# Biases of two output projections and of the feed-forward: from matmuls with a row of ones to GpSimd adds

## The diff under test

GpSimd adds the bias, spread over 128 partitions by a DMA, to the residual in SBUF (X for the two output projections, XN for the feed-forward) before VectorE adds the matmul result to it. The matmuls with a row of ones go. VectorE waits for the GpSimd add of a chunk before it reads that chunk in an output projection, and for all four before the feed-forward's loop; GpSimd's adds to XN wait for the transposes that read it. In the first output projection GpSimd's adds stand ahead of the memsets with which it begins the stage.

```diff
@@ -588,6 +588,8 @@
                 self.project.dve(eng)
 
             def pool(self, eng):
+                if self.output is not None:
+                    self.output.add_bias(eng)
                 self.project.set_values(eng)
                 if self.norm is not None:
                     self.norm.pool(eng)
@@ -1138,6 +1140,17 @@
                 self.w = self.weights[f"o{i}"]
                 self.turn = Turn([(attended[:, t], P) for t in range(NT)], self.turned, name="out_turn")
                 self.projected, self.added = sem("out_projected"), sem("out_added")
+                self.bias_rows = take(D) if bias is not None else None
+                self.bias_landed, self.bias_added = sem("out_bias_landed"), sem("out_bias_added")
+
+            def add_bias(self, eng):
+                if self.bias is None:
+                    return
+                eng.wait_ge(self.bias_landed, 16)
+                for c in range(NT // SPB):
+                    part = self.residual[:, c * SPB:(c + 1) * SPB, :]
+                    eng.tensor_tensor(part, part, self.bias_rows.unsqueeze(1).to_broadcast([P, SPB, D]),
+                                      ALU.add).then_inc(self.bias_added, 1)
 
             def pe(self, eng):
                 self.turn.pe(eng)
@@ -1150,9 +1163,7 @@
                         t, dst = 2 * n + h, PS[:, 2 + n % 4, h * D:(h + 1) * D]
                         for k in range(KH):
                             last = eng.matmul(dst, self.turned[:, k, t * P:(t + 1) * P], self.w[:, k, :],
-                                              start=(k == 0), stop=(k == KH - 1 and self.bias is None))
-                        if self.bias is not None:
-                            last = eng.matmul(dst, ones[0:1, :], self.bias, start=False, stop=True)
+                                              start=(k == 0), stop=(k == KH - 1))
                     last.then_inc(self.projected, 1)
 
             def act(self, eng):
@@ -1161,6 +1172,8 @@
             def dve(self, eng, norm):
 
                 for n in range(NT // 2):
+                    if self.bias is not None and n % 2 == 0:
+                        eng.wait_ge(self.bias_added, n // 2 + 1)
                     eng.wait_ge(self.projected, n + 1)
                     for h in range(2):
                         t = 2 * n + h
@@ -1175,6 +1188,8 @@
                     norm.tick(eng, t)
 
             def sp(self, eng):
+                if self.bias is not None:
+                    eng.dma_start(self.bias_rows, self.bias.to_broadcast([P, D])).then_inc(self.bias_landed, 16)
                 self.weights.sp(eng)
 
         class ExpertRows:
@@ -1627,6 +1642,8 @@
                 self.w1, self.w2 = take(KH, F1), take(self.FT, D)
                 self.b1 = take(self.FT)
                 self.affine = take(2, D)
+                self.b2_rows = take(D)
+                self.b2_landed, self.b2_added = sem("ffn_b2_landed"), sem("ffn_b2_added")
                 self.hidden = [take(self.FT, QB) for _ in range(2)]
 
                 self.y = [take(SPB, D) for _ in range(2)]
@@ -1648,6 +1665,8 @@
             def sp(self, eng):
                 self.output.sp(eng)
                 eng.dma_start(self.w1, a["w1"].rearrange("(k p) f -> p k f", p=P)).then_inc(self.loaded, 16)
+                eng.dma_start(self.b2_rows, a["rows"][ROW["b2"]:ROW["b2"] + 1, :].to_broadcast([P, D])
+                              ).then_inc(self.b2_landed, 16)
                 eng.dma_start(self.w2, a["w2"].rearrange("(t p) d -> p t d", p=P)).then_inc(self.loaded, 16)
                 eng.dma_start(self.b1, a["b1"]).then_inc(self.loaded, 16)
                 eng.dma_start(self.affine, a["affine"].rearrange("p (r d) -> p r d", r=2)).then_inc(self.loaded, 16)
@@ -1660,7 +1679,15 @@
                     eng.wait_ge(self.stored[x], 16 * (NB // 2 + 1))
 
             def pool(self, eng):
+                self.output.add_bias(eng)
                 self.norm.pool(eng)
+                eng.wait_ge(self.b2_landed, 16)
+                for c in range(NT // SPB):
+
+                    eng.wait_ge(self.turn.turned, KH * (c + 1))
+                    part = XN[:, c * SPB:(c + 1) * SPB, :]
+                    eng.tensor_tensor(part, part, self.b2_rows.unsqueeze(1).to_broadcast([P, SPB, D]),
+                                      ALU.add).then_inc(self.b2_added, 1)
                 with eng.Fori(0, NB // 2) as it:
                     for x in range(2):
                         eng.wait_ge(self.spread, it * 2 + (x + 1))
@@ -1683,9 +1710,8 @@
                         for h in range(2):
                             s, dst = 2 * half + h, PS[:, 4 + half, h * D:(h + 1) * D]
                             for f in range(self.FT):
-                                eng.matmul(dst, self.hidden[x][:, f, s * P:(s + 1) * P], self.w2[:, f, :],
-                                           start=(f == 0), stop=False)
-                            last = eng.matmul(dst, ones[0:1, :], rows[:, ROW["b2"], :], start=False, stop=True)
+                                last = eng.matmul(dst, self.hidden[x][:, f, s * P:(s + 1) * P], self.w2[:, f, :],
+                                                  start=(f == 0), stop=(f == self.FT - 1))
                         last.then_inc(self.mixed, 1)
 
                 with eng.Fori(0, NB // 2) as it:
@@ -1733,6 +1759,7 @@
 
             def dve(self, eng):
                 self.output.dve(eng, self.norm)
+                eng.wait_ge(self.b2_added, NT // SPB)
                 eng.sem_inc(self.added, 2)
                 for x in range(2):
                     eng.sem_inc(self.stored[x], 16)
@@ -1774,9 +1801,9 @@
 
         experts = Experts()
         attentions = [Attention(0, True, False), Attention(1, False, True), Attention(2, True, True)]
-        outputs = [Output(0, attentions[0].attended, X[:], X[:], rows[:, ROW["o0"], :]),
+        outputs = [Output(0, attentions[0].attended, X[:], X[:], a["rows"][ROW["o0"]:ROW["o0"] + 1, :]),
                    Output(1, attentions[1].attended, XN[:], XN[:], None),
-                   Output(2, attentions[2].attended, X[:], X[:], rows[:, ROW["o2"], :])]
+                   Output(2, attentions[2].attended, X[:], X[:], a["rows"][ROW["o2"]:ROW["o2"] + 1, :])]
         stages = [Setup(), Context(),
                   Prepare(0, attentions[0]), attentions[0],
                   Prepare(1, attentions[1], outputs[0]), attentions[1],
```

## What the kernel has to compute

```python
def _L0_xattn_ref(queries, keys, values, ...):
    ...
    return merged @ w_o.T + b_o

def _L1_xattn_ref(x, mem, Wq, Wkv, Wout, bout):
    ...
    return out @ Wout + bout

def _L1_ffn_ref(tgt, ...):
    ...
    h = jax.nn.relu(jnp.einsum('bsd,edf->besf', tgt, w1) + b1[None, :, None, :])
    eo = jnp.einsum('besf,efd->besd', h, w2) + b2[None, :, None, :]
    ...                                # only expert 0 has weight
    x = tgt + tgt2
    mean = jnp.mean(x, axis=-1, keepdims=True)
    var = jnp.mean(jnp.square(x - mean), axis=-1, keepdims=True)
    return (x - mean) * jax.lax.rsqrt(var + LN_EPS) * gamma + beta

x = x + _L0_xattn_ref(_layernorm(x), ctx_1024, ctx_1024, ...)
x = x + _L0_ffn_ref(_layernorm(x), ...)
x = x + _L1_xattn_ref(_layernorm(x), ctx_1024, ...)
x = x + _L1_ffn_ref(_layernorm(x), ...)
```

## The kernel as it stood

| | us |
|---|---|
| time, median of 3 | 3153.24 (3147.49 to 3155.53) |
| time of the profiled execution | 3157.73 |
| its span in the profile | 3156.0 |
| TensorE matmul busy | 2847.4 (90%) |
| VectorE busy | 1998.3 (63%) |
| ScalarE busy | 1667.5 (53%) |
| GpSimd busy | 339.9 (11%) |

### Profiler output for the unedited kernel

One profiled execution on the slowest core, in us unless ns is written; L12 is line 12 of the kernel. 1 busy time (PEld: TensorE's weight loads), 2 busy tenths in 40 slices (PEclk: granted clock), 3 DMA queues, 4 the chain that ended last, 5 costly groups with the idle time before them and its releaser, 6 DMA issues. The chain is left out here.

```text
span 3156.0 us, 45152 instructions
## 1 busy us (share of the span) xinstructions
PE 2847.4 (90%) x16446; PEld 1292.7 (41%) x16447; DVE 1998.3 (63%) x3663; ACT 1667.5 (53%) x3631; POOL 339.9 (11%) x508
## 2 busy tenths in 40 slices
PE   7799999998949999954999846999999999999997
PEld 4233333333523444342666522333343334333354
DVE  4598888872458888441222245888888888886123
ACT  3267777776215676820222121666777777778621
POOL 2200000001511111113000052000000000000000
PEclk9789999999969999967999966899999999999999
DMA  7600201001360220053100159000310220000100
GB/s 238 154 6 11 42 18 30 11 2 47 119 106 11 50 50 17 1 188 105 33 30 30 37 140 180 11 6 6 46 31 6 31 41 11 6 1 1 34 7 20
DMA packets 135965, 151.33 MB, mean 48 GB/s; under 512 B 16144, under 2 KB 115033, under 8 KB 135516
## 3 DMA queue, kind: packets, MB, share of 16 engines
q1 hardware_dynamic: 132700, 140.39, 18.1%
q0 software_dynamic: 3072, 8.39, 0.8%
HBM read 95.91 MB, written 52.24 MB: 47 GB/s over the span
## 5 line engine op out<-in xcount | busy, mean ns | idle before, releaser
L944 DVE TENSOR_REDUCE arena<-PS 128x1 f32<-128x512 f32 (+3 forms) x2784 | 1647.2, 662 | 308.4 <-PE PS L846 306.9
L918 ACT ACTIVATE arena<-PS 128x512 f32<-128x512 f32 (+4 forms) x2944 | 1400.3, 625 | 632.0 <-PE PS L863 631.2
L846 PE MATMUL PS<-arena 96*128 96x512 bf16 (+7 forms) x3824 | 990.1, 331 | 85.1 <-DMA arena<-k_parts_own 54.1
L863 PE MATMUL PS<-arena 99*128 99x512 bf16 (+4 forms) x2944 | 945.9, 372 | 14.8 <-DMA arena<-arena 8.3
L882 PE MATMUL PS<-arena 128*32 128x512 f32 (+4 forms) x5888 | 664.3, 570 | 0.7 <-ACT arena L918 0.4
L846 PEld LDWEIGHTS PS<-arena 96*128 96x128 bf16 x3824 | 332.4, 99 | 611.1 <-DVE arena L944 207.1
L863 PEld LDWEIGHTS PS<-arena 99*128 99x128 bf16 (+1 forms) x2944 | 277.0, 99 | 413.3 <-ACT arena L918 112.9
L882 PEld LDWEIGHTS PS<-arena 128*32 128x32 f32 (+1 forms) x5888 | 155.1, 109 | 307.6 <-issue 220.1
L1439 ACT ACTIVATE arena<-PS 128x352 f32<-128x352 f32 x78 | 36.2, 464 | 330.0 <-PE PS L1382 330.0
L1382 PE MATMUL PS<-arena 128*128 x624 | 203.3, 469 | 2.5 <-DVE arena L1569 2.5
L1029 POOL TENSOR_SCALAR_AFFINE_SELECT arena<-arena 128x512 f32<-128x512 f32 x128 | 81.3, 636 | 880.8 <-ACT arena L918 879.4
(11 more groups left out here) (142 smaller groups left out, 1575.8 us busy)
## 6 DMA issues: line engine op xcount, KB each, us to landing
arena<-q_parts SPq DMA_DIRECT2D x288, 64.0 KB, 2.4
arena<-k_parts_own SPq DMA_DIRECT2D x48, 256.0 KB, 9.4
arena<-k_parts_ctx SPq DMA_DIRECT2D x48, 200.1 KB, 12.3
q_parts<-arena SPq DMA_DIRECT2D x24, 384.0 KB, 2.5
v_own<-arena SPq DMA_DIRECT2D x32, 256.0 KB, 2.8
arena<-v_own SPq DMA_DIRECT2D x8, 1024.0 KB
v_ctx<-arena SPq DMA_DIRECT2D x24, 256.0 KB, 3.2
arena<-v_ctx SPq DMA_DIRECT2D x8, 768.0 KB
```

Of the source, the lines that this page charges most:

```text
L846: last = eng.matmul(PS[:, bank, at:at + w], lhs, rhs, start=(x == 0), stop=(x == len(todo) - 1))
L863: eng.matmul(PS[0:r, bank, q0:QB], self.k[par][0:SCORE_ROWS, j, k0:k0 + r], self.q[b][0:SCORE_ROWS, j, q0:QB], start=True, stop=True).then ...
L918: eng.activation(self.probs[count % self.DEEP][0:r, j, q0:QB], PS[0:r, bank, q0:QB], ACT.Exp, scale=SCALE).then_inc(self.probs_ready, 1)
L944: eng.tensor_reduce(self.peaks[n % 2][:, G * s + j:G * s + j + heads, c], PS[:, bank, 0:self.width(self.pieces[n % NB][k])].rearrange("p ( ...
```

## Timing with the edit

Run time went down by 0.94%.

The changed kernel takes 3123.73 us (median of 4 runs, 3120.84 to 3124.87) against 3154.30 us before (median of 4 with one more run of it): 30.6 us less, ratio 0.9906 with a 95% interval of 0.9889 to 0.9923. The profiled execution took 3120.84 us, its span is 3118.6 us. TensorE's matmuls were busy for 2806.4 us instead of 2847.4, GpSimd for 368.6 instead of 339.9.

A forecast was written before the change was run, and what follows sets the result against it. TensorE was taken to bound the projections with a bias and the feed-forward; savings of 20.6 + 12.5 us less 2 us for GpSimd adds gave 31 us, hence 3121 us, between 3111 and 3135 us.

The forecast's parts named there:

- The two projections run like the one without a bias: Output projections with a bias: first add to last pair of adds 13.3 us instead of 23.6, saving together 20.6 us.
- one small VectorE operation more in each of four chunks: Normalization in the two output projections with a bias: about 0.2 us per chunk on top of 12.5 us.
- One tile of the feed-forward costs 0.78 us less: Feed-forward, TensorE the limit: a 128-token tile falls from 4.28 to 3.5 us, 12.5 us for 16 tiles.
- A GpSimd add takes about 3.2 us and runs from 3 us after the stage begins: Bias adds of 128x1024 in a projection: four take 13 us, each chunk should be ready before its VectorE add.
- 1 us of loss per projection: Output projections with a bias: allowance for later chunks whose GpSimd add may come close to VectorE's add.
- The forecast's strongest way to a slower end: Both projections: GpSimd adds of some 10 us, VectorE loses about 20 us in each, near 3162 us; no separate chance given.

## Looking back

### Why the prediction was right

The forecast was 3121 us (3111 to 3135), from a sum of 20.6 us (the two projections) + 12.5 us (the feed-forward) - 2 us (loss by the GpSimd adds) = 31 us saved; measured were 3123.73 us, 30.6 us less than before. The main cause is the one forecast: the bias matmuls with a row of ones stood on TensorE's path in three places, and taking them out gives that time back, while the GpSimd adds that replace them lie mostly beside the path. In the profiled executions the stage with the first projection is 11.26 us shorter, the way from the start of the last stage (the second projection with a bias, then the feed-forward) to the feed-forward's first matmul 10.59 us, the feed-forward 10.97 us. With the change in the projections alone the kernel took 3135.95 us (ratio 0.9933), with the change in the feed-forward alone 3145.58 us (0.9966), both against 3154.65 us for the kernel before, run beside them; within the noise they make up the whole.

That the sum came so close is partly luck, for two errors nearly cancel. With the bias matmuls gone and no GpSimd add in their place (this kernel leaves the biases out) the three stretches are 12.26, 12.18 and 12.97 us shorter: 37.4 us, where the forecast had 33.1 us. The adds then cost 4.6 us of it, where the forecast had 2 us, and for another reason than the one given.

Point by point:

- *The two projections run like the one without a bias, 12.5 us from the first add to the last pair, plus 0.8 us for one small VectorE operation more in each of four chunks: 13.3 us instead of 23.6 us.* The measured 13.84 and 13.61 us are near, but not for that reason. Without the GpSimd adds the loop took 12.60 us in both projections: the small operation cost next to nothing, because VectorE still waited for TensorE there (0.46 and 0.53 us before the later sums of a chunk). What lengthened it to 13.6 and 13.8 us is the delay by the GpSimd adds, told below, which the forecast counted apart. Reading a neighbouring loop of the same kernel that lacks the disputed part was better than subtracting the bias records, whose busy time overlaps. Left out was that the bias matmuls of two tiles ahead of the first add go as well: VectorE's first add came 2.12 us after the projection's first matmul with weights instead of some 3.5 us, so 1.4 us more were saved in each.
- *One tile of the feed-forward costs 0.78 us less, 12.5 us in all.* The mechanism is right, the size slightly too small: a tile took 3.46 us instead of 4.28, 0.82 us less, 13.1 us for 16 tiles. The stretch from the first matmul to the end shrank by only 10.97 us. With the adds put behind the last transpose it shrank by 12.98 us (141.73 to 128.75); the missing 2 us were lost to TensorE's clock at the start of the stretch, granted at 0.50 (1.2 GHz) for the first 3.9 us, where it had been full (2.4 GHz) in the kernel before. The windows of the kernel before and of the changed one (us, busy us and records of PE, PEld, DVE, ACT and POOL, then the granted clock, the DMA share and GB/s):

```profile
3014.27:3018.20 3.93, 3.93 (x9) 1.81 (x10) 0.00 (x0) 0.88 (x2) 0.00 (x0) 1.00 0.00 0
...
2987.80:2991.70 3.90, 3.87 (x5) 1.81 (x6) 0.00 (x0) 0.00 (x0) 3.69 (x2) 0.50 0.00 0
```

- *A GpSimd add takes about 3.2 us and runs from 3 us after the stage begins.* Over-sized and too early: 2.36 us, from 4.8 us after the start, when the bias rows had landed. No chunk was late: in the changed kernel's trace VectorE's sums waited for TensorE, never for an add.
- *1 us of loss per projection, for chunks whose GpSimd add comes late.* The size was nearly right, the reason wrong. A VectorE step with both inputs in SBUF did not run beside a GpSimd add; it stood still until the add had ended. Without the twelve adds the steps of 3.32 us took 1.23 us, and the first projection's stage was 1.0 us shorter. The forecast had no such term for the feed-forward, where it cost most: the last two normalization steps took 4.53 us instead of 2.36, the transposes came later, and the first matmuls ran at 1.2 GHz for 3.9 us. Putting the adds behind the transposes won back 3.4 us in these stretches, though the total of that one execution, 3120.11 us, lies only 0.7 us under the fastest of the changed kernel's runs. Beside TensorE's matmuls the adds then cost nothing: from the first matmul to the end it took 128.75 us with the late adds and 128.76 us with none.

How the two engines exclude each other is seen where the feed-forward begins. The changed kernel's timeline has VectorE's last two normalization steps (L499) in one row, then the second of them alone, then GpSimd's second and third add (L1689):

```profile
2980.14 4.53 DVE L499 TENSOR_TENSOR XN<-XN,stats 128x1024 f32<-128x1024 f32 x2 [0.16 <-POOL stats L523]
...
2981.28 3.39 DVE L499 TENSOR_TENSOR XN<-XN,stats 128x1024 f32<-128x1024 f32 x1
...
2983.55 5.64 POOL L1689 TENSOR_TENSOR XN<-XN,arena 128x1024 f32<-128x1024 f32 x2
```

VectorE's first step ends at 2981.28, and GpSimd's first add runs to about 2983.55. VectorE's second step, recorded from 2981.28 (2981.28 + 3.39), ends at 2984.67, 1.12 us after that add: a whole step of 1.2 us behind it. GpSimd's second add then ends late in its turn: its record runs to 2986.85, 3.30 us instead of the 2.36 us of an add in the projections. They take turns, one instruction each, and neither is merely slowed. The Trainium skill has such a rule on the page "SBUF — State Buffer", in the section "Who interferes with whom": a VectorE instruction with two SBUF inputs contends with a GpSimd instruction that reads SBUF, and the lock on the ports they share is exclusive. The traces agree, with 3.39 us against 1.22 us. The same section of the Trainium skill says that an instruction of VectorE with at most one SBUF input, outside the two-port modes, does not contend; here the adds of PSUM to X took 0.42 us beside a running GpSimd add, as before.

The forecast's strongest way to a slower end, adds of 10 us each, was far off: their spacing is 9.30 / 4 = 2.3 us in the projections. The Trainium skill's "GPSIMD Engine Reference", section "4.1 Engine selection", puts GpSimd about 2 times behind VectorE for elementwise work with two inputs; 2.3 us against VectorE's 1.22 us for the same 128x1024 agrees.

What stays open is what decides the clock at the feed-forward's start. The granted clock was 0.50 and 0.56 in the first 3.9 us of the two kernels whose transposes had waited for VectorE's delayed step, and 1.00 in the four without that delay (the kernel before, the projections alone, no adds, late adds). The clock in the 7 us or so ahead of it does not tell the two groups apart: 0.50 and 0.77 in the first, 0.57 to 0.77 in the second. That is six executions, and the wait itself was short (0.52 and 0.74 us idle on TensorE): a link, not a proof.

### What to carry to other kernels

A rank-one matmul that adds a bias (one row of ones times the bias row) costs far more than its arithmetic where TensorE sets the pace: 0.8 us for each tile of 128 rows here, a fifth of the feed-forward's second matmul with its bias. Move it to an idle engine, price the move by a loop of the same kernel that lacks it, and then look at which steps of other engines work on SBUF at the same time as the engine that takes it over. A GpSimd add on SBUF cost nothing here beside TensorE's matmuls (14.08 us for a projection's 64 records with the adds and without) and VectorE's sums from PSUM (0.42 us each), but it should not meet VectorE's own steps on SBUF: where it can wait, let it wait until those are done, which was worth 3.4 us by the stages of one execution here.

### What the runs showed of the hardware

- A VectorE step on a tiny tile can wait for a long GpSimd instruction, and for two in a row. In the first projection the 128x4 step of 0.17 us took 3.74 us with the projections changed alone and 3.28 us with the late adds: through the rest of the fourth add and the whole memset of 1.82 us behind it. In the last stage with the projections changed alone, where no memset follows, it took 2.14 us, to the end of the fourth add. In the changed kernel's first projection the same step came 0.4 us before an add ended, slipped in between two adds (0.47 us), and the 128x1024 step behind it waited for the next add only and then ran beside the memset. Which of these happens seems to hang on when the step comes within an add; no run varied that alone. The first projection's stage took 119.21 us in the changed kernel, 120.71 us with the projections changed alone and 120.14 us with the late adds.
- A bias row spread over 128 partitions by a DMA was there for GpSimd some 4.8 us after its issue in the changed kernel (GpSimd began at 749.97 after an issue at 745.16, and at 2957.86 after one at 2953.11), and 3.8 to 4.8 us after it in the other runs with these adds. The 7 us of transposes at the start of a projection hid it.
- Two bias matmul records cost more than the rate of the others: a tile of the feed-forward lost 0.82 us with them, where two records at the 0.22 us of the others would be 0.44 us. The trace before shows a gap of 0.33 us in the weight loads (PEld) on either side of each bias matmul, here in the first projection, and none in the projection's weight loads in the trace after; that the gaps make the difference is not shown.

```profile
753.18 0.29 PEld L1155 LDWEIGHTS PS<-rows,ones 1*128 1x128 f32 x2 [0.33 <-issue]
...
753.80 0.73 PEld L1152 LDWEIGHTS PS<-arena 128*128 128x128 f32 x4 [0.33 <-issue]
```
